# Grouped attention: values times transposed probabilities four heads wide, with the rows scaled on GpSimd

## The edit

The values are now the stationary operand and the transposed probabilities of four heads, 512 columns, the moving one; the product comes out already transposed, so the transposes of the heads and their buffers are gone. The probabilities must then be divided before they are multiplied: VectorE takes the reciprocal of each row sum, and GpSimd multiplies the rows of `probs` in place, each step. `probs` has three buffers, `probsT` two of four heads each. The order of the steps on TensorE and VectorE changes. The core of the diff (declarations of semaphores and their resets are left out):

```diff
@@ -358,16 +358,16 @@
         xn = sb("xn", [P, TB, D])
         xnT = sb("xnT", [P, C, S])
 
-        shared = sb("shared", [P, max(9 * GW, 4 * KT * P + 4 * GW)])
+        shared = sb("shared", [P, max(9 * GW, 3 * KT * P + 2 * KT * GW + 2 * GW)])
         raw = shared[:, 0:3 * GW].rearrange("p (s h d) -> p s h d", s=3, h=REP)
         squares = shared[:, 3 * GW:5 * GW].rearrange("p (s h d) -> p s h d", s=2, h=REP)
         unit = shared[:, 5 * GW:7 * GW].rearrange("p (s h d) -> p s h d", s=2, h=REP)
         turned = shared[:, 7 * GW:9 * GW].rearrange("p (s h d) -> p s h d", s=2, h=REP)
-        probs = shared[:, 0:2 * KT * P].rearrange("p (s m) -> p s m", s=2)
-        probsT = shared[:, 2 * KT * P:4 * KT * P].rearrange("p (s k q) -> p s k q", s=2, k=KT)
-        at = 4 * KT * P
-        heads = shared[:, at:at + 2 * GW].rearrange("p (s h d) -> p s h d", s=2, h=REP)
-        headsT = shared[:, at + 2 * GW:at + 4 * GW].rearrange("p (s h q) -> p s h q", s=2, h=REP)
+        probs = shared[:, 0:3 * KT * P].rearrange("p (s m) -> p s m", s=3)
+        at = 3 * KT * P
+        probsT = [shared[:, at + s * KT * GW:at + (s + 1) * KT * GW].rearrange("p (k h q) -> p k h q", k=KT, h=REP) for s in range(2)]
+        at += 2 * KT * GW
+        headsT = shared[:, at:at + 2 * GW].rearrange("p (s h q) -> p s h q", s=2, h=REP)
         kT = sb("kT", [P, NKV, KT * P])
         v = sb("v", [P, KT, NKV * HD])
         qT = sb("qT", [P, TB, NH, P])
...
         ps_t = psum("ps_t", [P, 1024])
-        ps_o = psum("ps_o", [P, REP, HD])
+        ps_o = psum("ps_o", [P, REP, P])
         ps_m = psum("ps_m", [P, 512])
...
@@ -515,20 +516,10 @@
                 g, j, h = tile(u)
                 n = keys(j) // P
                 dve.wait_ge(probsT_psum, u + 1)
-                if u >= 2:
-                    dve.wait_ge(av_done, u - 1)
+                if u >= 2 * REP:
+                    dve.wait_ge(av_done, u // REP - 1)
                 src = ps_t[:, 0:n * P] if rope else ps_t[:, u % 2 * 512:u % 2 * 512 + M]
-                nc.vector.tensor_copy(probsT[:, u % 2, 0:n, :].rearrange("p k q -> p (k q)"), src).then_inc(probsT_ready, 1)
-
-            def normalise_heads(n):
-                a, b = n * REP, (n + 1) * REP
-                dve.wait_ge(av_done, b)
-                c = link(nc.vector.reciprocal(rinv[:, a:b], rsum[:, a:b]))
-                dve.wait_ge(dve_chain, c)
-                if n >= 2:
-                    dve.wait_ge(headsT_psum, n - 1)
-                nc.vector.tensor_tensor(heads[:, n % 2], ps_o[:],
-                                                    rinv[:, a:b].unsqueeze(2).broadcast_to([P, REP, HD]), ALU.mult).then_inc(heads_ready, 1)
+                nc.vector.tensor_copy(probsT[u // REP % 2][:, 0:n, h, :], src.rearrange("p (k q) -> p k q", q=P)).then_inc(probsT_ready, 1)
 
             with nc.vector.Fori(0, B) as b:
                 chain[0] = 0
@@ -543,16 +534,16 @@
                         normalise(norm[i - 2])
                     if i - 1 in norm:
                         variance(norm[i - 1])
-                for u in range(U + REP):
+                for u in range(U + 6):
+                    if 1 <= u <= U:
+                        dve.wait_ge(probs_ready, u)
+                        nc.vector.reciprocal(rinv[:, u - 1:u], rsum[:, u - 1:u]).then_inc(rinv_ready, 1)
                     if u < U:
                         maximum(u)
                     if 1 <= u <= U:
                         take_probsT(u - 1)
-                    n = (u - 5) // REP
-                    if u >= 5 and (u - 5) % REP == 0 and n < U // REP:
-                        normalise_heads(n)
-                    n = (u - 7) // REP
-                    if u >= 7 and (u - 7) % REP == 0:
+                    n = (u - 9) // REP
+                    if u >= 9 and (u - 9) % REP == 0:
                         dve.wait_ge(y_ready, n + 1)
                         row = resid[:, bass.ds(b * TB + n % TB, 1), :].rearrange("p a d -> p (a d)")
                         if n >= TB:
@@ -582,6 +573,11 @@
                             nc.gpsimd.tensor_tensor(
                                 turned[:, n % 2, :, lo:lo + HD // 2], raw[:, m % 3, :, hi:hi + HD // 2],
                                 table.broadcast_to([P, REP, HD // 2]), ALU.mult).then_inc(turned_ready, 1)
+                for u in range(U):
+                    g, j, h = tile(u)
+                    pool.wait_ge(rinv_ready, u + 1)
+                    row = probs[:, u % 3, 0:keys(j)]
+                    nc.gpsimd.tensor_scalar(row, row, rinv[:, u:u + 1], None, ALU.mult).then_inc(probs_scaled, 1)
                 end_turn(pool, turn_passed, turn_go["pool"])
 
         @block.scalar
@@ -642,21 +638,21 @@
                         rsqrt(norm[i - 1])
                     if i - 3 in norm:
                         take_unitT(norm[i - 3])
-                for u in range(U + REP):
+                for u in range(U + 5):
                     if u < U:
                         g, j, h = tile(u)
                         act.wait_ge(max_ready, u + 1)
-                        if u >= 2:
-                            act.wait_ge(probsT_psum, u - 1)
+                        if u >= 3:
+                            act.wait_ge(probsT_psum, u - 2)
                         src = ps_s[:, u % 2, 0:keys(j)] if rope else masked[:, u % 2]
-                        nc.scalar.activation(probs[:, u % 2, 0:keys(j)], src, ACT.Exp, bias=negmax[:, u:u + 1],
+                        nc.scalar.activation(probs[:, u % 3, 0:keys(j)], src, ACT.Exp, bias=negmax[:, u:u + 1],
                                                          scale=query_rs(u) if rope else -1.0, accum_out=rsum[:, u:u + 1]).then_inc(probs_ready, 1)
-                    n = (u - 6) // REP
-                    if u >= 6 and (u - 6) % REP == 0:
-                        act.wait_ge(headsT_psum, n + 1)
+                    n = (u - 8) // REP
+                    if u >= 8 and (u - 8) % REP == 0:
+                        act.wait_ge(av_done, n + 1)
                         if n >= 2:
                             act.wait_ge(y_ready, n - 1)
-                        nc.scalar.copy(headsT[:, n % 2].rearrange("p h q -> p (h q)"), ps_m[:]).then_inc(headsT_ready, 1)
+                        nc.scalar.copy(headsT[:, n % 2], ps_o[:]).then_inc(headsT_ready, 1)
                 end_turn(act, turn_passed, turn_go["act"])
 
         @block.tensor
@@ -712,36 +708,31 @@
 
             def transpose_probs(u):
                 g, j, h = tile(u)
-                pe.wait_ge(probs_ready, u + 1)
+                pe.wait_ge(probs_scaled, u + 1)
                 lag = 1 if rope else 2
                 if u >= lag:
                     pe.wait_ge(probsT_ready, u - lag + 1)
                 at = 0 if rope else u % 2 * 512
                 for k in range(keys(j) // P):
-                    last = nc.tensor.transpose(ps_t[:, at + k * P:at + (k + 1) * P], probs[:, u % 2, k * P:(k + 1) * P], ident[:])
+                    last = nc.tensor.transpose(ps_t[:, at + k * P:at + (k + 1) * P], probs[:, u % 3, k * P:(k + 1) * P], ident[:])
                 last.then_inc(probsT_psum, 1)
 
-            def values(u):
-                g, j, h = tile(u)
-                pe.wait_ge(probsT_ready, u + 1)
-                if h == 0 and u >= REP:
-                    pe.wait_ge(heads_ready, u // REP)
-                n = keys(j) // P
-                for k in range(n):
-                    last = nc.tensor.matmul(ps_o[:, h, :], probsT[:, u % 2, k, :], v[:, k, g * HD:(g + 1) * HD],
-                                            start=(k == 0), stop=(k == n - 1))
-                last.then_inc(av_done, 1)
-
-            def transpose_heads(n):
-                pe.wait_ge(heads_ready, n + 1)
+            def values(n, k):
+                g, j = n // TB, n % TB
+                last_k = keys(j) // P - 1
+                if k == 0:
+                    pe.wait_ge(probsT_ready, (n + 1) * REP)
+                    if n:
+                        pe.wait_ge(headsT_ready, n)
+                ins = nc.tensor.matmul(ps_o[:].rearrange("p h q -> p (h q)"), v[:, k, g * HD:(g + 1) * HD],
+                                       probsT[n % 2][:, k].rearrange("p h q -> p (h q)"), start=(k == 0), stop=(k == last_k))
+                if k == last_k:
+                    ins.then_inc(av_done, 1)
+
+            def output(n):
+                pe.wait_ge(headsT_ready, n + 1)
                 if n:
                     pe.wait_ge(y_added, n)
-                for h in range(REP):
-                    last = nc.tensor.transpose(ps_m[:, h * P:(h + 1) * P], heads[:, n % 2, h, :], ident[:])
-                last.then_inc(headsT_psum, 1)
-
-            def output(n):
-                pe.wait_ge(headsT_ready, n + 1)
                 g = n // TB
                 for h in range(REP):
                     last = nc.tensor.matmul(ps_m[:, 0:D], headsT[:, n % 2, h, :], wo[:, g * REP + h, :],
@@ -763,17 +754,18 @@
                         scores(i - NP - 1)
```

(25 more changed lines are left out.)

## The computation

```python
k_full = jnp.repeat(k_full, rep, axis=2)   # rep = 4 query heads on one key head
v_full = jnp.repeat(v_full, rep, axis=2)
scores = jnp.einsum('blhd,bmhd->bhlm', q, k_full) * scale + mask
probs = jax.nn.softmax(scores, axis=-1)
out = jnp.einsum('bhlm,bmhd->blhd', probs, v_full)
out = out.reshape(B, L, NUM_HEADS * HEAD_DIM)
return out @ wo
```

## Baseline

| what | number |
|---|---|
| device time, median of 3 | 2127.76 us |
| profiled execution, time / span | 2126.24 us / 2124.3 us |
| busy: TensorE, VectorE, ScalarE, GpSimd | 87%, 58%, 39%, 11% of the span |
| values (L731), layers 1 and 3, busy | 177.5 us (1408 instructions), 136.8 us (1024) |
| copy of the transposed probabilities (L521), layer 1 / layer 3 | 882 ns / 686 ns each, 128 of each |
| row maximum (L504, L506), layer 1; with the mask (L511), layer 3 | 891 ns and 214 ns; 691 ns |
| transposes (L721), layers 1 and 3, busy | 98.8 us (704 instructions), 78.9 us (512) |
| GpSimd multiplying rotated keys and queries by a table (L582), layer 1, 128x256, the most frequent of its work | 964 ns each, x64 |
| 1905 to 1938 us, end of a turn of layer 3: TensorE busy, granted clock | 33.00 of 33.00 us, 1.00 |
| 928 to 944 us, end of a turn of layer 1: TensorE busy, granted clock | 16.00 of 16.00 us, 1.00 |
| 1300 to 1400 us, another layer: TensorE busy, granted clock | 55.07 of 100 us, 0.78 |

### Profiler output for the unedited kernel

One profiled execution on the slowest core, in us unless ns is written; L12 is line 12 of the kernel. 1 busy time (PEld: TensorE's weight loads), 2 busy tenths in 40 slices (PEclk: granted clock), 3 DMA queues, 4 the chain that ended last, 5 costly groups with the idle time before them and its releaser, 6 DMA issues. The chain is left out here.

```text
span 2124.3 us, 30090 instructions
## 1 busy us (share of the span) xinstructions
PE 1857.6 (87%) x10669; PEld 1292.5 (61%) x10676; DVE 1224.7 (58%) x2681; ACT 833.0 (39%) x1747; POOL 239.5 (11%) x265
## 2 busy tenths in 40 slices
PE   5899989989989998994678883679989999898999
PEld 3566647856865884783355552546747567476776
DVE  4433356637647655666757776866565565664443
ACT  2222254335326325334556664534343343432222
POOL 0111121003003003002200002710000000000221
PEclk9999999999999999997899997889999999899999
DMA  5300020000000000002200003030000000000000
GB/s 231 124 1 0 1 87 1 1 11 1 1 2 10 1 1 11 1 1 70 81 11 12 2 2 139 1 126 1 1 10 0 10 0 0 10 0 0 1 1 20
DMA packets 12818, 52.12 MB, mean 25 GB/s; under 512 B 1952, under 2 KB 3232, under 8 KB 10144
## 3 DMA queue, kind: packets, MB, share of 16 engines
q1 hardware_dynamic: 12704, 50.54, 6.4%
HBM read 49.49 MB, written 1.05 MB: 24 GB/s over the span
## 5 line engine op out<-in xcount | busy, mean ns | idle before, releaser
L652 ACT ACTIVATE l1x_shared<-l1x_ps_s,l1x_small 128x640 f32<-128x640 f32 (+1 forms) x128 | 119.9, 937 | 282.3 <-DVE l1x_small L506 282.3
L504 DVE TENSOR_REDUCE l1x_small<-l1x_ps_s 128x1 f32<-128x640 f32 (+1 forms) x128 | 114.0, 891 | 113.0 <-PE l1x_ps_s L710 113.0
L731 PE MATMUL l1x_ps_o<-l1x_v,l1x_shared 128*128 128x128 f32 x1408 | 177.5, 275 | 0.0
L652 ACT ACTIVATE l3x_shared<-l3x_masked,l3x_small 128x512 f32<-128x512 f32 x128 | 92.4, 722 | 202.5 <-DVE l3x_small L511 202.5
L731 PEld LDWEIGHTS l1x_ps_o<-l1x_v,l1x_shared 128*128 128x128 f32 x1408 | 167.0, 192 | 0.0
L511 DVE CUSTOM_DVE_ANT_0 l3x_masked<-l3x_ps_s,weights 128x512 f32<-128x512 f32 x128 | 88.2, 691 | 84.7 <-PE l3x_ps_s L707 84.7
L731 PE MATMUL l3x_ps_o<-l3x_v,l3x_shared 128*128 128x128 f32 x1024 | 136.8, 277 | 0.0
L707 PE MATMUL l1x_ps_s<-l1x_kT,l1x_qT 128*128 128x512 f32 x256 | 134.6, 608 | 0.0
L707 PE MATMUL l3x_ps_s<-l3x_kT,l3x_qT 128*128 128x512 f32 x256 | 133.6, 604 | 0.0
L1082 PE MATMUL l0f_ps_u<-weights,l0f_xnT 128*128 128x512 f32 (+1 forms) x320 | 126.2, 538 | 0.0
L731 PEld LDWEIGHTS l3x_ps_o<-l3x_v,l3x_shared 128*128 128x128 f32 x1024 | 125.4, 193 | 0.3
(11 more groups left out here) (420 smaller groups left out, 3706.2 us busy)
## 6 DMA issues: line engine op xcount, KB each, us to landing
l1x_ctxT<-in_ctxT SPq DMA_DIRECT2D x5, 512.0 KB, 4.2
l3x_ctxT<-in_ctxT SPq DMA_DIRECT2D x5, 512.0 KB, 4.1
weights<-in_l0f_d SPq DMA_DIRECT2D x1, 2176.0 KB, 22.7
weights<-in_l0f_g SPq DMA_DIRECT2D x1, 2112.0 KB, 15.5
weights<-in_l0f_u SPq DMA_DIRECT2D x1, 2112.0 KB, 19.9
l0x_ctxT<-in_ctxT SPq DMA_DIRECT2D x4, 512.0 KB, 9.9
l0x_ctx<-in_ctx SPq DMA_DIRECT2D x4, 512.0 KB, 10.6
weights<-in_l1x_wq SPq DMA_DIRECT2D x1, 2048.0 KB, 12.8
```

The source lines that it names most:

```text
L504: c = link(nc.vector.tensor_reduce(negmax[:, u:u + 1], ps_s[:, u % 2, 0:keys(j)], AX_X, ALU.max, negate=True))
L652: nc.scalar.activation(probs[:, u % 2, 0:keys(j)], src, ACT.Exp, bias=negmax[:, u:u + 1], scale=query_rs(u) if rope else -1.0, accum_out=r ...
L731: last = nc.tensor.matmul(ps_o[:, h, :], probsT[:, u % 2, k, :], v[:, k, g * HD:(g + 1) * HD], start=(k == 0), stop=(k == n - 1))
```

## Timing with the edit

The edit cost 10.6% of the run time.

The changed kernel takes 2352.03 us (median of four runs, 2348.55 to 2352.51), beside 2126.45 us for the kernel before in the same comparison: a ratio of 1.1058, 95% interval 1.104 to 1.1075. It is 225.6 us slower, far beyond the forecast range.

What follows compares the result with a forecast made beforehand. A loop through TensorE, VectorE and GpSimd was to replace TensorE as the bound in layer 3: 2128 + 41 (layer 3) + 16 (turn ends) = 2185 us. It predicted 2182 us, between 2120 and 2245.

Steps and rivals of the forecast that it cites:

- TensorE bounds both attentions before, and the change takes some 40 us of its work: Layers 1 and 3: wide products and dropped head transposes save 0.65 us in each of 64 groups, if TensorE stays the bound.
- A loop through three engines replaces TensorE as the bound: Each step: reciprocal of u follows copy of u - 1, which waits for transposes, these for GpSimd; layer 3 2.8 against 2.2 us.
- GpSimd's instruction takes 1.0, 1.1 and 1.17 us: GpSimd's row multiplication at 512, 640 and 768 columns, by a line through 817 ns for 256 and 1348 ns for 1024.
- The loop of layer 3 is 2.8 us: Layer 3 step: transposes 0.6, copy 0.69, reciprocal 0.15, GpSimd 1.0, hand-overs and load 0.35; group 12.25 us, 41 us over 32 groups.
- "no change" in layer 1: Layer 1: loop 3.15 and 3.5 us, groups about 13.9 and 15.4 us against some 13.6 and 15.5 before.
- the tails: Ends of turns: the last group's values, now all there, add some 2 us in each of 8 turns, 16 us in the sum.
- a GpSimd slowed by VectorE or for a lower clock: Slower side: GpSimd slowed by VectorE beside it, or idle time lowering the granted clock, gives 2240 us and more; no separate chance.

## Review

### Why the prediction was wrong

The main cause: GpSimd's multiplication of a row with one operation takes 1.56 us for 512 columns and 1.88 and 2.20 us for 640 and 768, and it stands in a chain through TensorE, VectorE and GpSimd that every step must pass. A step of layer 3 takes 3.17 us by that chain, where TensorE needs 2.16 when the multiplication is left out. Writing the same multiplication with two operations (times the reciprocal, plus 0.0) brought it to 0.69, 0.80 and 0.91 us and the kernel from 2352.0 to 2146.7 us, still 22 us over the kernel before.

- **TensorE bounds both attentions before, and the change takes some 40 us of its work: right.** With GpSimd's multiplication left out the changed kernel took 2086.4 us, 38.3 us less than before, and a group of layer 3 10.58 instead of 10.96 us. That the sum came so close is in part luck: the forecast took 0.65 us off each group, and in that run a group of layer 3 lost only 0.38. The two savings came as forecast, 0.45 us for the heads' transposes and 0.16 for the wide products (0.86 instead of 0.90 us in each of four steps), but some 0.2 us went back, as the weight loads of the output products now wait for ScalarE's copy of the heads, a wait that the forecast did not have. The groups make 12 of the 17 us by which layer 3 was shorter there; layer 1 was 22 us shorter.
- **A loop through three engines replaces TensorE as the bound: right, and the reason why the time went up.** The forecast read it off the order of VectorE's list: the reciprocal of step u is issued behind the copy of step u - 1, which waits for transposes that wait for GpSimd. The trace shows each link start where the last one ends. With the same GpSimd work started by the exponential instead, the kernel took 2173.1 us, 179 us less.
- **GpSimd's instruction takes 1.0, 1.1 and 1.17 us: this is the step that failed.** It measured 1.56, 1.88 and 2.20. The forecast took its line from GpSimd's rows with a scalar for each row and with two operations. It looked like the nearest form, since it shares the scalar, but what counts is whether there is a second operation. The right rows were in the same trace, 1088 ns for 352 columns and 368 ns for 64, both with one operation: 2.5 ns a column, and 1.49 us for 512. Even for the two-operation form the line was too high in the middle, 1.0 against 0.69 us measured, because it rested on means: the 817 ns for 256 columns are the mean of eight instructions from 483 to 1557 ns. With the fastest of them, 483 ns, and the fastest of the 1024 columns, 1119 ns, the same line gives 0.70 us for 512.
- **The loop of layer 3 is 2.8 us: 3.17 measured.** GpSimd was 0.56 us longer than in the sum, while the rest of the loop was 1.61 instead of 1.8 us, as the copy can start 0.70 us after the transposes and the reciprocal 0.60 us after the copy. A group took 13.72 us instead of 12.25: two steps of 3.17 us, one of 3.95 with the output products in it, and one of 3.44 behind that, which the forecast had as another 2.8. Two groups in layer 1 took 35.4 us instead of 29.3, which is why "no change" in layer 1 failed too: there the loop was 3.73 us at 640 and 4.29 us at 768 columns instead of 3.15 and 3.5, where TensorE before had needed some 3.1 us a step (28.96 us for two groups, less about 2.1 us in each for heads and output products, over eight steps). Layer 1 lost 115 us and layer 3 110 us, where the forecast had 0 and 41 ahead of the tails.
- **The last group adds some 2 us at the end of a turn: about right.** At the end of the last turn of layer 3 the time from the last transposes of probabilities to the last addition to the residual went from 6.9 us (1935.7 to 1942.6) to 8.5 us (2160.4 to 2168.9). In layer 1 it went from 7.9 to 10.5 us in the first three turns, and to 12.1 in the last (1075.9 to 1088.0), where the granted clock was 0.87.
- **The range ended at 2245 us, 107 short of the time.** It allowed for a GpSimd slowed by VectorE or for a lower clock, up to 2240 us and more, but not for the other form, which by its own rows would have given a loop of 1.8 + 1.5 = 3.3 us in layer 3 and about 3.9 and 4.5 in layer 1.
- **VectorE beside GpSimd did not slow the multiplications.** The 128 of layer 3 lasted 1562 to 1567 ns, with VectorE's mask and maximum, one instruction, running at the same time. The Trainium skill, SBUF — State Buffer, section "Who interferes with whom", says that a VectorE instruction with at most one SBUF input outside the modes with two ports doesn't contend with GpSimd; the trace agrees, as those instructions read their other operand from PSUM and GpSimd's times don't spread. It was otherwise in the row that the forecast used: the two instructions of 1438 and 1557 ns ran beside VectorE's instructions of 2048 columns from SBUF to SBUF. That these were the cause is read from the overlap alone; no run took them away.
- **The granted clock is a side effect.** Over layer 3 it was 0.94 against 0.97 before, and from 520 to 560 us in layer 1 it was 0.83, with TensorE busy only 29.49 of 40 us. With the fast GpSimd form layer 3 was back at 0.97. The groups did not have it: from 1592 to 1606, from 1916 to 1985 and from 2093 to 2107 us, where each took 13.71 or 13.72 us, it was 1.00. It fell where turns end and begin, to 0.89 from 1661 to 1690 us; what it cost there wasn't measured.

### What to carry to other kernels

Before an engine is put into each step of a tuned chain, write down the loop from its output back to its next start, with every engine's list order in it; its length is added to the step in full where the loop is the longest, however idle the engine is. Price the new instruction by rows of the very same form, number of operations included, and not by the nearest in name; two rows with different widths give the slope. Look at the shortest and longest of a row before its mean is used, since a few long instructions raised one here from 483 ns to a mean of 817. An instruction that is scaled off the main path wants its operand from the earliest point that has it, and not from behind another engine's work for the step before.

### What the runs showed of the hardware

In this kernel GpSimd's `tensor_scalar` on float32 with one operation costs 2.5 ns a column, and with a second, empty one 0.84: (906 - 692) / 256 ns against (2202 - 1562) / 256 ns, in the same place of the same kernel. That the instruction with more to do is the faster, by 2.3 to 2.4 times, was not expected; why it is so, no run here shows. The scalar for each row adds little: with two operations 512 columns took 692 ns with it and 617 with constants, and with one operation 1562 ns with it and an estimated 1488 with a constant, by the slope from 1088 ns for 352 columns. The Trainium skill, GPSIMD Engine Reference, section "Engine selection", says that work with one input runs at roughly line rate on GpSimd; with the 1.2 GHz of its section "Specifications" that is an estimate of 0.83 ns a column. The form with two operations agrees with it, 0.84, and the form with one does not, 2.5: there the measurement decides.

In the changed kernel the transposes follow GpSimd's recorded end by some 0.06 us and shift with it when it gets shorter, so its recorded durations can be trusted here. The Trainium skill, Perfetto Trace Analysis, section "GPSIMD Engine Instruction", advises against taking a GpSimd span at its word; here the step from one start to the next fell by the same 0.87 us as the span.

Four products of 128 columns and one of 512 cost TensorE nearly the same: in layer 3 the values of a step took 0.90 us narrow and 0.86 us wide, and in layer 1 they were busy 177.5 us before and 174.6 in the changed kernel, although the weight loads fell from 1408 to 352.
